# The result turned into a row before its store, and small transfers moved from the weights' queue to ScalarE's

**Profile.** One profiled execution on the slowest core, in us unless ns is written; L12 is line 12 of the kernel. 1 busy time (PEld: TensorE's weight loads), 2 busy tenths in 40 slices (PEclk: granted clock), 3 DMA queues, 4 the chain that ended last, 5 costly groups with the idle time before them and its releaser, 6 DMA issues.

```text
span 438.2 us, 4458 instructions; the slowest of 8 cores (431.2 to 438.2 us)
## 1 busy us (share of the span) xinstructions
PE 384.1 (88%) x1764; PEld 332.8 (76%) x1764; DVE 340.2 (78%) x219; ACT 281.0 (64%) x210; POOL 72.9 (17%) x49
## 2 busy tenths in 40 slices
PE   1859796997999999999797999999896968999992
PEld 1439575875888999889685899999774856799991
DVE  3276567797898978877789988867589979977881
ACT  4255566766758776796794876656584687466740
POOL 3888800000000300200009000000019000000000
PEclk9988999898899999999998999999998999899998
DMA  7999999999999999999999999999999999999920
GB/s 194 252 317 332 282 341 319 283 303 328 346 347 338 331 339 334 333 339 346 285 362 333 343 335 343 342 333 334 247 347 333 309 341 317 340 338 343 326 108 0
DMA packets 24240, 135.41 MB, mean 309 GB/s; under 512 B 3322, under 2 KB 4860, under 8 KB 15252
## 3 DMA queue, kind: packets, MB, share of 16 engines
q1 hardware_dynamic: 23288, 134.09, 92.9%
q0 software_dynamic: 896, 0.92, 1.6%
q10 hardware_dynamic: 36, 0.13, 0.1%
HBM read 134.99 MB, written 0.13 MB: 308 GB/s over the span
## 4 chain that ended last, share of the span: by engine, by line
DMA 35%; PE 25%; DVE 22%; ACT 10%; issue 3%; POOL 2%; SPq 1%; ACTq 0%; DVEq 0%
DMA raw<-wc 28%; PE ps L710 24%; DVE w_lo L649 18%; ACT w_hi L529 7%; DMA raw<-w 4%; DMA raw<-w3t 3%; POOL x L413 2%; ACT w_hi L525 1%; ACT w_hi L524 1%; DVE xT_hi L619 1%; DVE w_hi L649 1%; PE ps L666 1%; DVE xT_lo L445 1%; DVE tmp L581 1%; ACT tmp L425 0%
## 5 line engine op out<-in xcount | busy, mean ns | idle before, releaser
L649 DVE TENSOR_TENSOR w_lo<-raw,w_hi 128x2624 fp32r<-128x2624 f32 (+11 forms) x121 | 292.3, 2442 | 78.2 <-ACT w_hi L529 76.2
L529 ACT CAST w_hi<-raw 128x2624 fp32r<-128x2624 f32 (+9 forms) x115 | 233.8, 2049 | 120.4 <-DMA raw<-wc 57.2
L710 PE MATMUL ps<-w_hi,xT_hi 128*128 128x438 f32 (+1 forms) x252 | 60.1, 366 | 4.2 <-ACT w_hi L529 3.2
L710 PE MATMUL ps<-w_lo,xT_hi 128*128 128x438 f32 (+3 forms) x252 | 59.4, 364 | 0.6 <-DVE w_lo L649 0.6
L710 PE MATMUL ps<-w_hi,x0T_hi 128*128 128x438 f32 (+2 forms) x196 | 52.8, 380 | 6.4 <-DVE x0T_lo L445 3.0
L710 PEld LDWEIGHTS ps<-w_hi,xT_hi 128*128 128x128 f32 x252 | 47.1, 189 | 9.5 <-issue 4.7
L710 PE MATMUL ps<-w_hi,xT_lo 128*128 128x438 f32 (+1 forms) x240 | 54.1, 360 | 0.0
L710 PE MATMUL ps<-w_lo,x0T_hi 128*128 128x438 f32 (+2 forms) x196 | 50.2, 370 | 1.3 <-DVE w_lo L649 1.3
L710 PE MATMUL ps<-w_hi,x0T_lo 128*128 128x438 f32 (+2 forms) x196 | 50.9, 369 | 0.0
L710 PEld LDWEIGHTS ps<-w_lo,xT_hi 128*128 128x128 f32 (+1 forms) x252 | 47.1, 189 | 4.8 <-DVE w_lo L649 2.2
L710 PEld LDWEIGHTS ps<-w_hi,xT_lo 128*128 128x128 f32 x240 | 45.3, 189 | 2.5
(11 more groups left out here) (75 smaller groups left out, 205.6 us busy)
## 6 DMA issues: line engine op xcount, KB each, us to landing
raw<-wc SPq DMA_DIRECT2D x54, 1312.0 KB
raw<-w3t SPq DMA_DIRECT2D x16, 1313.0 KB
raw<-wh SPq DMA_DIRECT2D x12, 1024.0 KB
raw<-w SPq DMA_DIRECT2D x8, 1024.0 KB
raw<-wc SPq DMA_DIRECT2D x4, 1314.0 KB
raw<-w3t SPq DMA_DIRECT2D x8, 438.0 KB, 12.1
raw<-wc SPq DMA_DIRECT2D x2, 1308.0 KB
raw<-w SPq DMA_DIRECT2D x4, 512.0 KB, 8.8
```

The costliest lines, as they stand in the source:

```text
L529: nc.scalar.copy(slot_view(w_hi, i, cols=cols), slot_view(raw, i, cols=cols)).then_inc(s_hi, 1)
L649: nc.vector.tensor_tensor(slot_view(rests, i, rest_rows, cols), slot_view(raw, i, rows, cols), slot_view(w_hi, i, rows, cols), ALU.subtrac ...
L710: return nc.tensor.matmul(ps[:, ph.bank0 + c, 0:n], stationary, moving[:, a:a + n], start=start, stop=stop)
```

**Old kernel.**

- device time, median of 3 (lowest, highest): 439.79 us (439.61, 442.65)
- span of the profiled execution, slowest core: 438.2 us (cores: 431.2 to 438.2)
- TensorE busy: 384.1 us, 88%
- VectorE busy: 340.2 us, 78%
- ScalarE busy: 281.0 us, 64%
- GpSimd busy: 72.9 us, 17%
- bytes moved, mean rate: 135.41 MB, 309 GB/s
- transfers under 512 bytes: 3,322 of 24,240 packets

**Task.**

```python
B, EMB, N_NUM, N_CAT = 1024, 64, 13, 26          # D = (2+13+26)*64 = 2624
x0 = concatenate([user_emb[user], item_emb[item],
                  (numeric[:, :, None] * num_W + num_b).reshape(B, -1),
                  cat_tables[j][categorical[:, j]] for the 26 tables], axis=-1)   # (B, 2624)
x = x0
for i in range(4):
    x = x0 * (x @ Wc[i] + bc[i]) + x             # Wc[i]: 2624 x 2624
h = relu(x0 @ W0 + b0)                           # W0: 2624 x 1024
for i in range(3):
    h = relu(h @ Wh[i] + bh[i])                  # Wh[i]: 1024 x 1024
out = sigmoid(concatenate([x, h], -1) @ Wf + bf) # (B, 1), all float32
```

**Change tried.** Eight small loads (indices, `f_in`, biases, features, identity, `v_in`) are issued by ScalarE's queue at its start instead of SyncE's, in a slightly other order. The two bias stores are issued by ScalarE's queue before the tile ("NM", 3) instead of by SyncE's before the load of the sixth tile (`i == RAW`). At the end TensorE multiplies `logit` with the identity into one row of PSUM, the sigmoid reads that row, and the store writes one row of 128 numbers.

```diff
-BIAS_SPLIT = ("NM", 2)
+BIAS_SPLIT, BIAS_STORE = ("NM", 2), ("NM", 3)
...
-        part, logit, res = sb("part", [P, 8]), sb("logit", [P, 1]), sb("res", [P, 1])
+        part, logit, res = sb("part", [P, 8]), sb("logit", [P, 1]), sb("res", [1, P])
...
         @block.sync
-            sp.dma_start(idx[:], idx_in).then_inc(s_idx, 16)
-            sp.dma_start(idx_c[:], idx_cst).then_inc(s_idx, 16)
-            sp.dma_start(f_raw[:].rearrange("p t c -> p (t c)"), f_in).then_inc(s_f_in, 16)
             for i, (ph, t) in enumerate(TILES):
-                if i == 1:
-                    sp.dma_start(feat, feats).then_inc(s_feat, 16)
-                    sp.dma_start(num_fold, fold).then_inc(s_feat, 16)
-                    sp.dma_start(ident[:], ident_in).then_inc(s_ident, 16)
-                    sp.dma_start(v_raw[:], v_in).then_inc(s_v_in, 16)
-                    sp.dma_start(bias[0:N_BIAS_ROWS], bias_in).then_inc(s_bias_in, 16)
-                if i == RAW:
-                    sp.wait_ge(s_bias_split, 2)
-                    for r, b in enumerate((bias_hi, bias_lo)):
-                        sp.dma_start(bias_dram[r].rearrange("(p c) -> p c", c=P), b[0:N_BIAS_ROWS].bitcast(f32)
-                                     ).then_inc(s_bias_out, 16)
...
             sp.wait_ge(s_bias_out, 32)
             sp.wait_ge(s_res, 1)
-            sp.dma_start(out, res[:]).then_inc(s_stored, 16)
+            sp.dma_start(out.rearrange("p c -> c p"), res[:]).then_inc(s_stored, 16)
             sp.wait_ge(s_stored, 16)
...
         @block.scalar
+            act.dma_start(idx[:], idx_in).then_inc(s_idx, 16)
+            act.dma_start(idx_c[:], idx_cst).then_inc(s_idx, 16)
+            act.dma_start(f_raw[:].rearrange("p t c -> p (t c)"), f_in).then_inc(s_f_in, 16)
+            act.dma_start(bias[0:N_BIAS_ROWS], bias_in).then_inc(s_bias_in, 16)
+            act.dma_start(feat, feats).then_inc(s_feat, 16)
+            act.dma_start(num_fold, fold).then_inc(s_feat, 16)
+            act.dma_start(ident[:], ident_in).then_inc(s_ident, 16)
+            act.dma_start(v_raw[:], v_in).then_inc(s_v_in, 16)
             act.wait_ge(s_ones, 1)
...
                 if at == BIAS_SPLIT:
                     act.wait_ge(s_bias_in, 16)
                     nc.scalar.copy(bias_hi[0:N_BIAS_ROWS], bias[0:N_BIAS_ROWS]).then_inc(s_bias_split, 1)
+                if at == BIAS_STORE:
+                    act.wait_ge(s_bias_split, 2)
+                    for r, b in enumerate((bias_hi, bias_lo)):
+                        act.dma_start(bias_dram[r].rearrange("(p c) -> p c", c=P), b[0:N_BIAS_ROWS].bitcast(f32)
+                                      ).then_inc(s_bias_out, 16)
...
-            act.wait_ge(s_logit, 1)
-            nc.scalar.activation(res[:], logit[:], ACT.Sigmoid).then_inc(s_res, 1)
+            act.wait_ge(s_logit_row, 1)
+            nc.scalar.activation(res[:], ps[0:1, 7, 0:P], ACT.Sigmoid).then_inc(s_res, 1)
...
         @block.tensor
+            pe.wait_ge(s_logit, 1)
+            nc.tensor.matmul(ps[0:1, 7, 0:P], logit[:], ident[:], start=True, stop=True).then_inc(s_logit_row, 1)
```

More of the change, by code:

```diff
@@ L312, in build @@
         s_y_sum, s_y = sem("s_y_sum"), sem("s_y")
-        s_part, s_logit, s_res, s_stored = sem("s_part"), sem("s_logit"), sem("s_res"), sem("s_stored")
+        s_part, s_logit, s_logit_row = sem("s_part"), sem("s_logit"), sem("s_logit_row")
+        s_res, s_stored = sem("s_res"), sem("s_stored")
         s_chain = sem("s_chain")
```

**After the run.** Change in run time: -1.2%.

| | before | after |
|---|---|---|
| device time, median (lowest, highest), 4 runs each | 440.36 us (439.61, 442.65) | 438.21 us (434.32, 442.83) |
| ratio | | 0.9884, 95% interval 0.9838 to 0.993 |
| span of the profiled execution, slowest core | 438.2 us | 441.0 us |

A forecast was written before the change was run, and what follows sets the result against it. The prediction placed the change's effect at the kernel's two ends, with nothing overlapping the last store and the transfer engines full after the start. Sum: 439.8 - 4.1 (end) - 0.7 (start) = 435.0 us, range 433.0 to 437.3.

The forecast's parts named there:

- The end's gain: Kernel's end: store as one run minus 4.5 us, turn by TensorE plus 0.4, together minus 4.1 us.
- The store: Last store, as one run of 512 bytes: estimated 2.5 us instead of about 7, minus 4.5 us.
- The turn: Kernel's end: TensorE's turn adds one short matmul and one semaphore hop to the chain, plus 0.4 us.
- an earlier start of the weights: Kernel's start: first weights could issue 1.4 us earlier; half counted as small loads share the engines, minus 0.7 us.
- ScalarE's table load and first copies: Kernel's start: eight issues of some 0.42 us push these by about a microsecond; the weights' queue absorbs that.
- So I count nothing: Sixth tile's load, held by the bias stores' wait until 21.22 us: transfer engines full with four tiles queued, no gain.
- The rival named ahead: Start: late small loads delay 26 gathers, x0 turns stall TensorE beyond the end's gain, 441 us; no separate chance given.

**Why the prediction was right in its number and wrong in its steps for the start.**

- **The main cause of the measured gain is the end.** With only the turn by TensorE and the store as one run of 512 bytes the kernel took 0.9884 of the time before on one chip (interval 0.9825 to 0.9943) and 0.9883 on another (0.9836 to 0.9929), the same as the whole change measured first, 0.9884. In the trace the store of 128 four-byte pieces ended the span 7.4 us after its issue; as one run it takes 1.6.
- **The end's gain was forecast as 4.1 us and is 5.3.** The step held; its sizes were off. The store was taken as 2.5 us, from a bound of 3.3 that a load of 112 KB showed among other loads; on idle transfer engines it took 1.6. The turn was taken as 0.4 us and added 0.5: the sigmoid starts 0.64 us behind the reduction's start instead of 0.19.
- **That an earlier start of the weights gives 0.7 us was wrong.** The weights do start 1.4 us earlier, but with the eight small loads alone moved the kernel took 1.0042 times as long (1.0007 to 1.0076), about 1.8 us more. The small loads, now beside the weights instead of ahead of them, land late, and two things that wait for them give the lead back. The sixth tile, held until the biases are split, was issued at 22.89 instead of 21.22 us, and on four cores the transfer engines fell to 202 to 221 GB/s between 22 and 33 us, where they had moved 277 to 317. And the gathers, which wait for the indices, began at 9.0 to 11.0 us instead of 5.5 to 6.1, so that TensorE waited up to 9.7 us for their rows near 60 us (at most 2.9 before).
- **That ScalarE's table load and first copies move by about a microsecond was wrong too.** Its eight issues alone take 3.4 us by the forecast's own 0.42 us each. In the first profile its table load starts 4.5 us later (5.24 instead of 0.74) and its first copy 4.7 us later (9.74 instead of 5.01), as that copy's data landed late as well.
- **"So I count nothing", of the bias stores, was the step that failed.** Only the hold on SyncE's queue was weighed; the landing on the new queue was not weighed at all. With the two stores alone moved the kernel took 1.0171 times as long (1.0116 to 1.0225), 7.5 us; with the hold kept as well, still 1.0119 (1.0056 to 1.0182). ScalarE needs the stores landed before it can read the biases back, and it copies no weights while it waits. On SyncE's queue this came by 33.2 us, 12 after the issue, with no wait seen; on ScalarE's own queue it came 17 to 30 us after on the cores that stalled, and in the first profile of the whole change the transfer engines were only 0.43 to 0.70 busy between 44 and 66 us.
- **The bytes tell the same.** Over the first 110 us the eight cores moved 301 GB/s on average before, 295 with the small loads alone moved, 278 with the stores alone, and 303 with both start moves and the old end, whose profile had no stall; the three profiles of the whole change give 276, 290 and 283. At some 330 GB/s, what the later stretches run at, a lack of 6 GB/s over 110 us is 2 us and one of 22 to 23 about 7.5 us, near the 1.8 and 7.5 us measured.
- **So the number was met with luck, for a sum that does not hold in general.** The first ratio rests on two executions, of 434.32 and 437.09 us; a third, of 442.83 us, was the stalled one, and with it the ratio is 0.994. On another chip, side by side, the end alone took 433.6 us, the whole change 440.4, the whole change with the stores put back on SyncE's queue 434.9, the kernel before 439.33. There the start moves took all of the end's gain, and the new queue of the stores took 5.5 of their 6.8 us. A further chip gave 1.0048 (0.997 to 1.0126) for the whole change.
- **The rival named ahead was right in its mechanism and too large in its price.** It said that small loads against weights under way land late, that the gathers are delayed and that TensorE stalls on their rows, for 441 us. With the small loads alone moved the slowest core's chain runs this way, from the late indices over the gathers to TensorE's turns at 62.70 us, but all of it costs 1.8 us and not the 6 that 441 us would take. (Before, the gathers filled GpSimd to 55.6 us on the profiled core, and not to about 48 as the forecast read.) In the whole change the larger harm came another way, which the rival did not name: through ScalarE's wait for the small load `v_in`, there at 28 us, 23.7 after its issue, and for its own stores.
- **Which cores stall** can be told in the traces from one figure, though no run set it on purpose: the weights that SyncE's queue has been given and has not yet moved when the stores are issued. Up to 1.21 MB, the biases were read back 5 to 13 us later (14 cores of four profiles with both start moves); from 1.20 to 1.81 MB, 17 to 25 us later (18 cores), mostly when that queue had run empty.
- **What stays open:** why the first comparison found the whole change at 434 and 437 us. That those two executions escaped the stall would fit, but neither was profiled. The start moves with the old end cost nothing (1.0015, 0.9981 to 1.0048) and the same moves in the whole change about 7 us (1.0043 against 0.9883); the first were timed on one chip only and the second on another, so chip and chance are not told apart.

**What to carry to other kernels.**

A last store of many tiny pieces is bare time at the end: look at the time between its issue and the end of the span, and make it one run, even at the price of an engine's extra step. In this kernel the small transfers that something waits for were best left ahead of the bulk loads, on their own queue; before moving one elsewhere, look at what the bulk queue still has to move at that time, follow what waits for its landing, above all an engine whose stream also feeds the bulk, and time the parts of such a change apart, as one may hide the other.

**What the runs showed of the hardware that was not expected.**

- Two queues on the same transfer engines did not share them evenly in time. Two stores of 62 KB took about 29 us beside a weights' queue that passed 1,181 packets in that time (255 of the stores' queue), and about 6 us when it passed 141. The Trainium skill, page "DMA: Bandwidth & Descriptors", section "Issuing engines are not separate DMA queues", says that transfers issued by different engines interleave on the same transfer engines and that issuing from several saves only the issue time. The runs agree that nothing more was gained, as the first weights left 1.4 us earlier and the start moves alone took 1.0015 of the time before; and they show a loss beside it, 1.0171 with the two stores alone moved.
- A store of 512 bytes from one partition ended the span 1.5 to 1.6 us after its issue on every core of the profiled execution; the same bytes from 128 partitions took 6.6 to 7.8 us to land.
- Eight cores of one execution can differ by 16 us at the same instruction (421.4 and 437.2) though they do the same work. The stall is not needed for it: with the end alone changed, where every core began to read the biases back by 34.2 us, the last reduction started at 420.2 to 434.9 us, and in the kernel before at 423.2 to 430.3.
